# Three filler units in place of eight between the linear projections and the experts

## The diff under test

The numbers of filler units at the last five calls of `keep_warm` become smaller: 3 to 2 ahead of the first scores, 1 to 0 ahead of the second scores, 2 to 1 ahead of the transposition, 1 to 0 ahead of the output projection and 1 to 0 ahead of the experts. The three calls with 0 then issue nothing. The computation is the same.

```diff
-WARM = {"start": 9, "query_weights": 6, "norm": 8, "features": 3, "mask": 1, "divide": 2, "copy": 1, "center": 1}
+WARM = {"start": 9, "query_weights": 6, "norm": 8, "features": 2, "mask": 0, "divide": 1, "copy": 0, "center": 0}
```

## What the kernel has to compute

```python
x = x + cross_attention(layernorm(x), ctx, ctx)      # 16 heads of 64, 257 keys
x = x + linear_attention(layernorm(x))               # below
x = x + experts(layernorm(x))                        # 8 experts, top 2, and a shared MLP

def linear_attention(x):                             # x: (32, 32, 256), 16 heads of 16
    q, k, v = x @ Wq.T, x @ Wk.T, x @ Wv.T
    qf, kf = softplus(q) + 1e-6, softplus(k) + 1e-6
    kv, z = running sums over t of kf_t v_t^T and of kf_t
    out_t = (qf_t @ kv_t) / (qf_t . z_t + 1e-6)
    return out @ Wo.T
```

## Baseline

| what | value |
|---|---|
| median of 3 runs | 117.93 us (117.51 to 118.07) |
| profiled execution, its own time | 117.32 us |
| its span, on the slowest core (core 3) | 115.6 us |
| PE / PEld / DVE / ACT / POOL busy | 95% / 83% / 48% / 52% / 66% |
| core 3 | span 115.6 us, mean granted TensorE clock 0.832 |
| cores 0, 1, 2, 4, 5 | spans 114.4 to 115.6 us, clock 0.834 to 0.841 |
| cores 6, 7 | spans 104.1 and 105.9 us, clock 1.000 |
| core 3 from 62 to 76 us | PE busy 13.68 of 14.00 us, granted clock 0.81 |
| share of the span in the chain that ended last | PE 88%, DMA 7%, DVE 2%, ACT 1% |

### Profiler output for the unedited kernel

How to read it: one execution, slowest core, us unless ns; L and a number is a source line. 1 busy time by engine, 2 the same in 40 slices (tenths; PEclk the granted TensorE clock), 3 DMA queues, 4 the chain that set the end, 5 groups by cost and what they waited for, 6 DMA issues and landing times.

```text
span 115.6 us, 2421 instructions; the slowest of 8 cores (104.1 to 115.6 us)
## 1 busy us (share of the span) xinstructions
PE 109.4 (95%) x936; PEld 96.0 (83%) x936; DVE 55.8 (48%) x163; ACT 60.6 (52%) x138; POOL 75.9 (66%) x73
## 2 busy tenths in 40 slices
PE   4968999999999999999998999999999999999990
PEld 2328998899898998987873967999999999999990
DVE  0521375899579386740117447366524413430531
ACT  4100194747287567959204793189386844743210
POOL 5300199997990874798991959649459999890200
PEclk9999988888888888888888888888888888888886
DMA  2998969999996028001999700039908400000001
GB/s 64 167 312 281 294 234 259 401 331 294 343 366 244 22 70 335 9 0 45 313 277 300 299 0 6 0 101 297 399 26 316 183 0 0 0 6 0 0 3 45
DMA packets 5277, 19.18 MB, mean 166 GB/s; under 512 B 1041, under 2 KB 2834, under 8 KB 3474
## 3 DMA queue, kind: packets, MB, share of 16 engines
q1 hardware_dynamic: 5122, 19.03, 50.5%
q10 hardware_dynamic: 144, 0.00, 0.1%
HBM read 18.90 MB, written 0.13 MB: 165 GB/s over the span
## 4 chain that ended last, share of the span: by engine, by line
PE 88%; DMA 7%; DVE 2%; ACT 1%; issue 1%; SPq 0%
PE ps L957 7%; PE ps L958 7%; PE ps L959 7%; DMA wq<-in_wqT 7%; PE ps L1239 6%; PE ps L1234 6%; PE ps L1233 6%; PE ps L1029 6%; PE ps L1061 4%; PE ps L1014 4%; PE ps L1130 4%; PE ps L1075 4%; PE ps L998 4%; PE ps L985 3%; PE ps L1249 3%; PE ps L1032 3%
## 5 line engine op out<-in xcount | busy, mean ns | idle before, releaser
L495 POOL TENSOR_TENSOR fw_l<-fw_raw,fw_h 128x768 fp32r<-128x768 f32 (+2 forms) x30 | 50.4, 1708 | 13.6 <-ACT fw_h L522 13.6
L522 ACT ACTIVATE fw_h<-fw_raw 128x768 fp32r<-128x768 f32 (+2 forms) x30 | 22.1, 791 | 0.0
L1233 PE MATMUL ps<-fw_h,x_h 128*128 128x384 f32 (+1 forms) x38 | 14.6, 386 | 0.0
L931 DVE TENSOR_TENSOR hT_l<-ps,hT_h 128x384 fp32r<-128x384 f32 (+1 forms) x10 | 5.3, 530 | 19.2 <-ACT hT_h L522 19.2
L1234 PE MATMUL ps<-fw_l,x_h 128*128 128x384 f32 (+1 forms) x38 | 13.8, 364 | 0.0
L966 PE MATMUL ps<-ident 128*128 128x512 f32 (+3 forms) x24 | 10.8, 566 | 1.6 <-POOL ident L440 1.6
L647 ACT ACTIVATE sg<-ps,lnt 128x384 f32<-128x384 f32 (+1 forms) x10 | 5.5, 553 | 10.4 <-PE ps L1239 10.4
L1239 PE MATMUL ps<-fw_h,x_l 128*128 128x384 f32 (+1 forms) x38 | 10.7, 367 | 0.0
L560 ACT ACTIVATE ps<-ps,mx 128x257 f32<-128x257 f32 x16 | 7.2, 448 | 5.3 <-DVE mx L753 2.8
L966 PEld LDWEIGHTS ps<-ident 128*128 128x128 f32 x24 | 5.4, 240 | 5.1 <-issue 3.1
L957 PE MATMUL ps<-fw_h,hT_h 128*128 128x256 f32 (+1 forms) x28 | 8.9, 316 | 0.0
(11 more groups left out here) (155 smaller groups left out, 246.9 us busy)
## 6 DMA issues: line engine op xcount, KB each, us to landing
fw_raw<-in_ffn SPq DMA_DIRECT2D x9, 1152.0 KB, 9.7
ct<-in_ctxT SPq DMA_DIRECT2D x4, 258.0 KB, 10.3
wq<-in_wqT SPq DMA_DIRECT2D x1, 1024.0 KB, 7.7
wk<-in_wk SPq DMA_DIRECT2D x1, 1024.0 KB, 10.8
cn<-in_ctx SPq DMA_DIRECT2D x4, 256.0 KB, 9.3
wv<-in_wvT SPq DMA_DIRECT2D x1, 1024.0 KB, 16.3
wo<-in_woT SPq DMA_DIRECT2D x1, 1024.0 KB, 14.4
lw<-in_lwT SPq DMA_DIRECT2D x1, 1024.0 KB, 16.7
```

What stands on the lines that cost most here:

```text
L495: nc.gpsimd.tensor_tensor(fw_l[s][:, w], fw_raw[s][:, w], f32(fw_h[s][:, w]), ALU.subtract).then_inc(fw_low, 1)
L522: return nc.scalar.activation(dst, src, ACT.Identity)
L1233: mm(dst, x3_h[:, kc, :], weights(fw_h, kc), start=kc == 0, stop=False)
```

## A guess before measuring

The prediction took TensorE's own program, partly filler, to set the pace; the filler removed ahead of five steps sums to 0.26 + 0.19 + 0 + 0.27 + 0.2 = 0.9 us, forecasting 117.1 us, range 116.4 to 118.0.

## Measured

New time over old: 0.988, so faster.

The changed kernel takes 116.63 us (median of 6 runs, 116.46 to 116.70) against 117.93 us before (6 runs, 117.29 to 118.30). The ratio is 0.988, 95% interval 0.9858 to 0.9903. Forecast were 117.1 us, 0.8 us less than the 117.93; measured are 1.3 us less.

What follows compares the result with a forecast made beforehand.

Steps and rivals of the forecast that it cites:

- neither GpSimd nor the routing chain gave any of it back: Behind the experts' start: the gain should last to the end, though GpSimd's low parts and the routing chain could return some.
- TensorE's own program sets the pace there: Where the change acts, TensorE is busy 13.68 of 14.00 us from 62 to 76 us, partly with filler.
- The sum of 0.26 + 0.19 + 0 + 0.27 + 0.2 = 0.9 us by place: Gains ahead of first scores, second scores, transposition, output projection and experts, in that order, 0.9 us in all.
- 0.07 us for such a release: Second scores: start 68.67 us, mask done 68.41; less the 0.07 us that releases take elsewhere, the gain is 0.19 us.
- still behind their operands: First scores: with one unit less they start at about 67.05 us, after the queries by parity at 66.93; gain 0.26 us.
- the unit ahead of the experts: Ahead of the experts: a unit of the same size as that ahead of the output projection, put at 0.2 us.
- The zero ahead of the transposition: Ahead of the transposition: no gain, as its second half waits for the division anyway.
- The size of the whole: Whole kernel: 0.9 us less from the places summed, giving 117.1 us; faster had chance 0.58.
- the strongest way to a slower kernel: Transposition to experts: new gaps drop the clock to 1.2 GHz, about 119.6 us; chance of slower 0.12.
- the 2.6 us: Added time if the 4.2 us from 71.4 to about 75.6 us ran 0.81 / 0.5 times as long.
- the cores ending ten microseconds earlier don't matter: Cores 6 and 7 end ten microseconds earlier, so they were claimed not to matter.

## Afterwards

### Why the prediction held, and what it mis-sized

**The main cause.** On the cores that set the end, whose granted clock is 0.81 in this stretch (called held here; the others, at 1.00, free), TensorE ran filler products while the operands of the next product were already there, and the change took 0.90 us of them away: 9.64 us before and 8.74 us after from the value projection to the experts' second product. Behind that point both kernels take the same, 35.85 and 35.84 us to the last transposition of the experts, so that neither GpSimd nor the routing chain gave any of it back.

**The claim that TensorE's own program sets the pace there: right.** Taking away only the units around the scores gave 0.32 us, taking away only those around the output projection 0.48 us, together 0.80 us; the whole change gave 0.81 us beside the same executions of the kernel before, and doubling the latter two units cost 0.50 us. That these medians meet to 0.01 us is luck: the 95% interval of the 0.32 us reaches from 0.7 less to 0.1 more, that of the 0.50 us from 0.2 less to 1.2 more. The timelines show the same prices at the same places and a clock of 0.81 in all of them, and the mean span of the held cores with a clock of 0.83 to 0.845 bears them out: 115.2 us before, 114.9 without the units around the scores, 114.7 without those around the output projection, 115.7 with the latter doubled, 114.4 and 114.1 with the whole change.

**The sum of 0.26 + 0.19 + 0 + 0.27 + 0.2 = 0.9 us by place: right.** The two profiles show 0.23 and 0.16 us around the scores, 0.24 us from the numerators to the output projection and 0.26 us ahead of the experts, 0.90 us with rounding. The terms miss by 0.03 to 0.06 us each, and that they cancel in the sum is luck. The misses are of two kinds. After the change both scores start 0.15 us behind the end of what they wait for, the first behind the queries by parity (67.06 to 67.21), the second behind the mask (68.30 to 68.45). The prediction took 0.07 us for such a release at the second and none at the first, where it had the scores "still behind their operands"; with 0.15 us the starts before the change, 0.38 and 0.26 us behind the operands, leave 0.23 and 0.11 us, which is what came (0.23, and 0.12 from the first to the second scores). And the unit ahead of the experts was priced at 0.2 us by a guess where the profile of before showed 0.27 us for one of the same size.

**The zero ahead of the transposition: right.** The weight load of its second half waited 0.38 us for the division before and 0.51 us after, its product not at all before and 0.23 us after. With one of its two units alone taken away the kernel took 117.53 us (3 executions with a held core), beside 117.42 us of before.

**The size of the whole: too small against the first comparison.** That gave 1.30 us less, 1.1 to 1.7 us by its interval, of which the traces hold 0.90. The median after came again (116.63 and 116.61 us); that of before didn't: 117.93 us in the first comparison, 117.42 us over 10 and 117.27 us over 8 later executions with a held core. The remaining 0.4 us thus seem to lie in the kernel before's executions and not in a further step of the change; so 116.63 us is nearer to the low end of the range (116.4) than the mechanism accounts for. What made them slower isn't settled. Executions with more held cores take longer: with two held the kernel before has a median of 117.15 us (10 executions) and the changed one 116.28 (3), with four or more 117.73 (8) and 116.67 (8), which is 0.87 and 1.06 us less. How many were held in the slow executions of before isn't on record. And of its 54 later held cores three had a mean clock of only 0.820 to 0.829, with spans of 115.8 to 116.6 us, and none of the 52 held cores of the changed kernel had one below 0.83.

**The price of the strongest way to a slower kernel, a fall of the clock in the new gaps at 119.6 us: the mechanism and the stretch are real, the cores were wrong.** On the cores held at 0.81 the change left the clock alone. On free cores it fell to 1.2 GHz far more often: a mean below 0.99 on 13 of 42 free cores of the changed kernel and on 3 of 114 of the kernel before, where the changed kernel's cores with such a mean end at 106.7 to 108.2 us and the other free ones at 103.4 to 106.9. Four cores with a mean of 0.90 to 0.94, two of them of the changed kernel, are counted with neither kind. The mean doesn't say where the clock fell: of the three such cores of the changed kernel that were profiled, two fell between the numerators and the experts, as predicted for the held ones, and one at 8 to 14 us, far ahead of the change. The price was near too: a core whose clock fell took 8.36 us from the numerators to the experts' second product, beside 4.97 us on a core of the same execution whose clock stayed, and without a pause of 0.74 us that is 2.65 us more. That it meets the 2.6 us is in part luck, as those were for a fall from 0.81 and this one is from 1.00. As long as one core is held near 115 us that costs nothing. Without a held core the changed kernel took 109.87 us in its only such execution and the kernel before 107.66 to 109.62 us in three; a loss there is likely and not shown. The prediction said that the cores ending ten microseconds earlier don't matter; that is so only while others are held. One step further, with no units at all, the median was 117.46 us beside 117.27: six of the twelve held cores kept their clock and were 1.0 us shorter than before, and the six with a mean clock of 0.823 to 0.825 were 1.5 us longer than those.

The Trainium skill ("TensorE: Matmul & The Clock Gate", section "What's actually happening") says that a clock gate lets 1.2 GHz pass when the array has been idle and 2.4 GHz when it has been busy. The two levels agree with the 1.00 and 0.50 of the free cores; ahead of such a fall TensorE was less busy, not idle: 1.39 of 2.00 us on the core with the pause of 0.74 us. The same page ("Seeing it yourself") tells of a peak-current limit that takes a whole die to 13/16 of the clock, 0.8125, once three of its cores run dense products. The 0.81 agrees; that a whole die goes down doesn't hold here: in an execution without the two units around the output projection cores 0 and 1 were at 0.836 and 0.835 with cores 2 and 3, on the same die, at 1.000. The measurement decides.

### What to carry to other kernels

Price a filler by place: from the end of the next product's last operand, plus the release, to that product's start in the timeline. Where that distance is zero the filler costs no time; where it is a unit long the filler costs a unit on every core that sets the end. Then ask which cores set the end and at what clock, and read the mean clock of every core of every execution, as a median of times hides a gap that pays on held cores and can lose on free ones. Cut filler in steps: here taking away five units out of eight gained 0.8 us, and with the last three gone too, half of the held cores lost more by the clock than the units had cost.

### What the runs showed that was not expected

- The same kernel on the same chip took 116.99 to 118.36 us when at least one core was held at 0.81 of the clock and 107.66 to 109.62 us when none was; which cores were held changed from execution to execution.
- Free cores gain less from the change than held ones: 0.45 us in place of 0.90 from the value projection to the experts' second product (8.66 us on free core 6 before, 8.21 us on free core 3 of an execution of the changed kernel). On these two cores the step from the value projection to the first scores is 1.76 us in both (59.05 to 60.81 and 59.04 to 60.80), as the scores there wait for VectorE's operands and not for the filler.
- On many free cores TensorE pauses for up to 1.03 us amid the 128 small products of the numerators, and the profile shows no releaser; no held core shows such a pause. They look like the cause of the falls of the clock, but neither suffice for one nor are needed: with the two units around the output projection doubled, cores paused for 0.78 and 1.03 us and stayed at 1.00, and with no units two cores fell to 0.50 without any pause. What TensorE waits for in them wasn't tried.
- By units left (mean clock below 0.99 on free cores): 3 of 114 with eight units, 2 of 42 with ten, 3 of 54 without those around the scores, 1 of 38 without those around the output projection, 6 of 38 with one less ahead of the transposition, 13 of 42 with three units, 24 of 52 with none. All but one of the falls seen in the profiles lie between 64 and 73 us. The unit ahead of the transposition costs no time, and taking away that one alone seems to bring more falls; the counts are small, and cores of one execution may not be independent.
